# A macaron block on one core: preparation of the first sequences reordered, with a second buffer for the first parts

## What was changed

On VectorE the weight's grid moves from ahead of the first quantization to behind it, with tiles of its own; its turned copy goes through another bank. On TensorE the mask tiles 0 to 7 come first, then the turned rows; copies of the table are used from tile 12 on, not from tile 6. The first parts get a second buffer (every other part), in room that masks 4 and 5 leave; each buffer has semaphores of its own. Norms and the loop over the four parts are regrouped, GpSimd sets the stack's ones ahead of the first part and adds the output bias behind the shift rows, ScalarE takes the bounds' exponential after 11 mask logarithms, not after 14. The first head's shift rows go from the on-chip tile to its stack directly, in four transfers.

```diff
-COPIES, FIRST_COPIED = 3, (6, 2)
+BOUNDS_AT = 10
+COPIES, FIRST_COPIED = 3, (12, 2)
-OUT_GROUP = {1: "a", 2: "a", 4: "a", 5: "a", 6: "a", 7: "a", 3: "b", ...
+OUT_GROUP = {1: "h", 2: "a", 4: "i", 5: "i", 6: "a", 7: "a", 3: "b", ...
...
+        QPN_ODD = big(0, 1536).bitcast(BF16).rearrange("p (a s l) -> p a s l", a=3, s=2)
+        def qpn_of(n, j):
+            return QPN_ODD if n == 0 and j % 2 else QPN
+        KP_ODD = big(2048, 768).bitcast(BF16).rearrange("p (a l) -> p a l", a=3)
+        def kp_of(n, j):
+            return KP_ODD if n == 0 and j % 2 else KP
...
+        def store_name(n, j, q):
+            return f"first_out_{q}{j % 2}" if n == 0 else f"parts_out_{q}"
+        def parts_stored(engine, n):
+            if n == 0:
+                for e in range(2):
+                    engine.wait_ge(s[f"first_out_q{e}"], 16 * QB // 2)
+                    engine.wait_ge(s[f"first_out_k{e}"], K_STORES // 2)
...
 # GpSimd
             pool.wait_ge(s["val_ready"], HALF_TILES)
+            lnm_stored(pool, 1)
+            pool.wait_ge(s["xa_biased"], QB)
+            pool.memset(KT[QK_ROWS:ALL_ROWS, :, :, :], 1.0).then_inc(s["ones_set"], 1)
+            pool.wait_ge(s["ones_set"], 1)
             for j in range(QB):
-                chain(0, j)
+                residue(0, j, "q")
+                lo_part(0, j, "q")
+                residue(0, j, "k")
                 store_q(pool, 0, j)
+                lo_part(0, j, "k")
                 store_k(pool, 0, j)
-                if j == 0:
-                    lnm_stored(pool, 1)
-                    pool.memset(KT[QK_ROWS:ALL_ROWS, :, :, :], 1.0).then_inc(s["ones_set"], 1)
-                    pool.wait_ge(s["ones_set"], 1)
-                start_after(0, j)
             pool.wait_ge(s["zeros_out"], 16 * 3)
-            lnm_stored(pool, 1)
+            lnm_stored(pool, 2)
             load_stack(pool, 0)
             pool.wait_ge(s["bound_copied"], 1)
+            for t in range(T):
+                pool.dma_start(QT[QK_ROWS:ALL_ROWS, 0, :, 128 * t:128 * t + 128],
+                               CB4[T * head_of(0) + t:T * head_of(0) + t + 1, :, :, :]).then_inc(s["first_stack"], 16)
             pool.dma_start(SHIFT_D[0]..., CB4...).then_inc(s["first_out_shift"], 16)
-            load_shift(pool, 0)
+            for j in range(QB):
+                start_after(0, j)
...
 # ScalarE
+                if k == 0 and m == 0:
+                    parts_stored(act, 0)
...
-            lnexp(0, 1, 0)
             for i in range(8):
+                if i in (0, 2):
+                    lnexp(0, 1, i // 2)
                 ln_mask(i)
-                if i == 0:
-                    lnexp(0, 1, 1)
...
-                if i == 13:
+                if i == BOUNDS_AT:
                     first_bound_exp()
...
 # VectorE: the weight's grid (15 operations, w_grid) moved from ahead of grid(0) to here
             grid(0)
+            W, Y, Z, Q, Z8, SAME, GAP, D = (WG[:, i, :] for i in range(8))
+            ...
             first_xd_copy(0)
             first_xd_copy(1)
+            ve.wait_ge(s["w_turned"], 1)
+            w(ve.tensor_scalar(WDT[:, :], R_PS[:, 0:H], 0.5, None, ALU.mult))
...
+            rstd(0, 1, 0)
+            norm(0, 0)
+            norm(0, 1)
             stats1(0, 2)
+            first_xnt(0)
             stats1(0, 3)
-            for e in range(2):
-                rstd(0, 1, e)
-                norm(0, 2 * e)
-                norm(0, 2 * e + 1)
-            first_xnt(0)
             for j in range(QB):
                 first_full(j, "q")
+                hi_part(0, j, "q")
                 first_square(j, "q")
-                hi_part(0, j, "q")
                 if j + 1 < QB:
                     first_xnt(j + 1)
+                if j == 0:
+                    rstd(0, 1, 1)
+                    norm(0, 2)
                 first_full(j, "k")
                 mid_part(0, j, "q")
                 first_square(j, "k")
                 hi_part(0, j, "k")
+                if j == 0:
+                    norm(0, 3)
+                negative(0, j)
                 v_part(0, j)
                 mid_part(0, j, "k")
-                negative(0, j)
                 k_top(0, j)
...
 # TensorE
+            for t in range(8):
+                val(t)
+            turn_xd0(0, 0)
+            turn_xd0(0, 1)
+            val(8)
+            val(9)
+            pe.wait_ge(s["w_grid"], 14)
+            pe.transpose(R_PS[:, 0:H], WG[:, 5, :], IDENT[:, :]).then_inc(s["w_turned"], 1)
+            val(10)
             pe.wait_ge(s["w_grid"], 15)
-            steps = {9: (turn_xd0, 0, 1), 10: (ffn0, 0), 11: (ffn0, 1), 12: (turn_xd0, 2, 3), 13: (ffn0, 2), 14: (ffn0, 3)}
-            for t in range(HALF_TILES):
+            ffn0(0, 0)
+            ffn0(0, 1)
+            steps = {11: (turn_xd0, 2, 3), 12: (ffn0, 2), 13: (ffn0, 3)}
+            for t in range(11, HALF_TILES):
...
-            steps = [(2, turn_xn, 2), (2, project_k, 1), (2, project_v, 1), (2, norms_k, 1), (0, norms_q, 1),
-                     (2, project_q, 2), (1, turn_xn, 3), (1, project_k, 2), (1, project_v, 2), (1, norms_k, 2),
-                     (0, norms_q, 2), (0, project_q, 3), (0, project_k, 3), (0, project_v, 3)]
+            steps = [(0, turn_xn, 0), (0, project_q, 0), (0, turn_xn, 1), (0, project_k, 0), (0, project_v, 0),
+                     (0, project_q, 1), (0, norms_k, 0), (0, norms_q, 0),
+                     (0, project_k, 1), (2, turn_xn, 2), (1, project_v, 1), (0, project_q, 2), (1, norms_k, 1),
+                     (2, norms_q, 1),
+                     (1, project_k, 2), (1, turn_xn, 3), (1, project_v, 2), (0, project_q, 3), (1, norms_k, 2),
+                     (2, norms_q, 2),
+                     (1, project_k, 3), (1, project_v, 3), (0, norms_k, 3), (0, norms_q, 3)]
```

More of the change, by code:

```diff
@@ L43 @@
 K_LOADS = 16 * (2 * len(GROUPS) + 1)
+FIRST_LOADS = 16 * (2 * len(GROUPS) + T)
 CH = 128 // NH
@@ L68 @@
 HALF_TILES = 16
-COPIES, FIRST_COPIED = 3, (6, 2)
-OUT_GROUP = {1: "a", 2: "a", 4: "a", 5: "a", 6: "a", 7: "a", 3: "b", 0: "c", 8: "d", 9: "e", 10: "e", 11: "e",
+BOUNDS_AT = 10
+COPIES, FIRST_COPIED = 3, (12, 2)
+OUT_GROUP = {1: "h", 2: "a", 4: "i", 5: "i", 6: "a", 7: "a", 3: "b", 0: "c", 8: "d", 9: "e", 10: "e", 11: "e",
              12: "e", 13: "f", 14: "f", 15: "g"}
-GROUP_SIZE = {g: list(OUT_GROUP.values()).count(g) for g in "abcdefg"}
+GROUP_SIZE = {g: list(OUT_GROUP.values()).count(g) for g in "abcdefghi"}
 FIRST = dict(stats_ve=(0, 2, 4, 8), centre_ve=9, lnexp_act=10, rstd_ve=12, reduce_ve=14, scales_ve=16,
@@ L183, in macaron_kernel, with k_parts_of, q_parts_of @@
         XNTS = [XNT, OTS[:, :]]
-        Q_PARTS = [QPN[:, a, 0, :] for a in range(3)]
-        K_PARTS = [KP[:, 2 - a, :] for a in range(3)]
+        QPN_ODD = big(0, 1536).bitcast(BF16).rearrange("p (a s l) -> p a s l", a=3, s=2)
[4 more added lines that the diff above has]
+            return KP_ODD if n == 0 and j % 2 else KP
+        def k_parts_of(n, j):
+            return [kp_of(n, j)[:, 2 - a, :] for a in range(3)]
+        def q_parts_of(n, j):
+            return [qpn_of(n, j)[:, a, 0, :] for a in range(3)]
         SQR = XDT[0][:, :].bitcast(BF16).rearrange("p (i l) -> p i l", i=2)
@@ L209, in macaron_kernel @@
         POS = room[:, 46 * LC:47 * LC]
+        WG = room[:, 47 * LC:47 * LC + 8 * H].rearrange("p (i l) -> p i l", l=H)
         TRIG_D = nc.dram_tensor("trig_parts", [2, 3, FUNCS, NH, L], BF16).ap()
@@ L227, in macaron_kernel @@
                 xa_biased xn_ready xn_turned xnt_ready q_psum k_psum v_psum q_f k_f q_sq k_sq
-                q_hi k_hi q_r1 k_r1 q_mid k_mid q_lo k_lo q_neg first_out_q first_out_k first_out_shift first_stack parts_out_q parts_out_k v_ready
+                q_hi k_hi q_r1 k_r1 q_mid k_mid q_lo k_lo q_neg first_out_q0 first_out_q1 first_out_k0 first_out_k1 first_out_shift first_stack parts_out_q parts_out_k v_ready
                 guard_set norms_k k_top norms_q bound_sq bound_exp bound_row bound_turned bound_copied cb_set bound_out
@@ L260, in head_of @@
             return HEAD_ORDER[m % NH]
-        def store_names(n):
-            return ("first_out_q", "first_out_k") if n == 0 else ("parts_out_q", "parts_out_k")
+        def store_name(n, j, q):
[5 more added lines that the diff above has]
+                    engine.wait_ge(s[f"first_out_k{e}"], K_STORES // 2)
+            else:
+                engine.wait_ge(s["parts_out_q"], 16 * QB * n)
+                engine.wait_ge(s["parts_out_k"], K_STORES * n)
         def stack_name(m):
@@ L339, in store_q @@
             engine.dma_start(Q_D[slot_of(n), :, :, j % 2, j:j + ns, :].rearrange("p a s l -> p a (s l)"),
-                         QPN[:, :, 0:ns, :].rearrange("p a s l -> p a (s l)")).then_inc(s[store_names(n)[0]], 16)
+                         qpn_of(n, j)[:, :, 0:ns, :].rearrange("p a s l -> p a (s l)")).then_inc(s[store_name(n, j, "q")], 16)
         def store_k(engine, n, j):
@@ L347, in store_k @@
```

(80 more changed lines are left out.)

## The computation

```python
x = x + 0.5 * ffn(layernorm(x))
x = x + attention(layernorm(x))
x = x + 0.5 * ffn(layernorm(x))

def ffn(x):                      # fp6 grid in blocks of 32, for rows and for the weight
    xq, xs = mx_quantize(x); wq, ws = mx_quantize(weight)
    return (xq * xs) @ (wq * ws).T + bias

def attention(x):                # 16 heads of 8, 512 positions
    scores = q @ k.T / sqrt(8)
    val = sin(pq)*cos(pk) + sin(pk)*cos(pz) + sin(pz)*cos(pq) - threshold   # per head
    mask = sigmoid(val / (temperature + 1e-6))
    scores = scores + 0.3 * log(mask + 1e-6)
    return softmax(scores) @ v @ Wo + bo
```

## Baseline

| | before |
|---|---|
| time, median of 3 runs | 877.73 us (876.89 to 878.03) |
| profiled execution | 877.97 us, span 876.0 us |
| busy share of the span | PE 84%, ACT 76%, DVE 63%, POOL 22% |
| first score matmul (line 1614) starts | 137.93 us |
| first q of the first part is taken from PSUM (line 1437) | 70.63 us |
| last row of bounds is copied (line 1197) ends | 125.9 us |
| granted TensorE clock, 63 to 100 us / 120 to 138 us / 155 to 175 us | 0.70 / 0.50 / 1.00 |

### One profiled run, no edit

The page is one execution under the profiler, slowest core; times in us unless marked ns, Lnnn a source line. Parts: engine busy times, 40 slices in busy tenths (PEclk is TensorE's granted clock), DMA queues, the critical chain, the costliest instruction groups (busy, mean ns, idle before and its releaser), DMA issues.

```text
span 876.0 us, 13047 instructions
## 1 busy us (share of the span) xinstructions
PE 738.6 (84%) x4355; PEld 259.7 (30%) x4355; DVE 556.2 (63%) x1464; ACT 669.2 (76%) x799; POOL 191.0 (22%) x164
## 2 busy tenths in 40 slices
PE   0376626999999999999999999999999998999844
PEld 0043311232333323333333234223321331331234
DVE  8866573866889756899784456885433457432265
ACT  1379654888888788888888888888888887888811
POOL 0305750202353203163240031341200002000011
PEclk9987755999999999999999999999999999999987
DMA  5529497865666674756867538668676555456101
GB/s 148 121 77 370 174 314 248 254 209 160 200 207 198 196 222 138 221 185 165 248 191 231 180 114 234 204 170 247 200 225 186 173 173 173 150 192 208 42 1 53
DMA packets 56071, 162.11 MB, mean 185 GB/s; under 512 B 14121, under 2 KB 24497, under 8 KB 45579
## 3 DMA queue, kind: packets, MB, share of 16 engines
q1 hardware_dynamic: 51740, 154.36, 57.4%
q0 software_dynamic: 1808, 5.94, 2.1%
q10 hardware_dynamic: 2446, 0.89, 0.5%
HBM read 117.87 MB, written 43.29 MB: 184 GB/s over the span
## 4 chain that ended last, share of the span: by engine, by line
PE 53%; DVE 20%; ACT 10%; issue 8%; DMA 6%; POOL 2%; SPq 1%; ACTq 0%; DVEq 0%; POOLq 0%
PE S_PS L1614 19%; PE O_PS L1628 18%; ACT BIG L738 9%; DVE S_PS L1212 5%; PE F_PS L1515 4%; PE R_PS L1637 3%; PE F_PS L1510 2%; DMA PART<-trig_parts 2%; DMA k_parts<-PART 2%; PE P_PS L1552 1%; DVE PART L1114 1%; PE P_PS L1515 1%; DVE SC L1053 1%; DVE XC L1098 1%; DVE BIG L1043 1%
## 5 line engine op out<-in xcount | busy, mean ns | idle before, releaser
L738 ACT ACTIVATE BIG<-S_PS 128x1024 f32<-128x1024 f32 x512 | 508.5, 1023 | 109.9 <-PE S_PS L1614 107.6
L1614 PE MATMUL S_PS<-BIG 98*128 98x512 bf16 x1024 | 311.3, 389 | 37.4 <-DMA BIG<-shift_rows 13.7
L1212 DVE COPY S_PS<-BIG 128x512 f32<-128x512 f32 x256 | 159.6, 687 | 180.7 <-ACT BIG L738 178.5
L1628 PE MATMUL O_PS<-BIG,VX 128*9 128x512 f32 x2048 | 268.4, 597 | 1.2 <-ACT OTS L747 1.2
L1614 PEld LDWEIGHTS S_PS<-BIG 98*128 98x128 bf16 x1024 | 79.2, 98 | 290.7 <-ACT BIG L738 136.1
L572 POOL TENSOR_TENSOR XDT<-PART 128x512 bf16<-128x512 f32 x24 | 28.8, 1201 | 292.9 <-ACT PART L706 292.9
L1628 PEld LDWEIGHTS O_PS<-BIG,VX 128*9 128x9 f32 x2048 | 30.8, 88 | 103.4 <-issue 98.7
L549 POOL TENSOR_TENSOR X<-X,BFH 128x512 f32<-128x512 f32 x16 | 24.0, 1521 | 155.2 <-DVE BIG L1043 120.2
L588 POOL TENSOR_TENSOR PART<-PART 128x512 bf16<-128x512 f32 x32 | 41.5, 1297 | 38.5 <-DVE PART L1120 38.5
L581 POOL TENSOR_TENSOR PART<-PART 128x512 f32<-128x512 f32 x32 | 39.6, 1239 | 42.6 <-DVE PART L1114 41.2
L779 ACT ACTIVATE BIG<-S_PS,TEMP 128x1024 f32<-128x1024 f32 x32 | 34.4, 1111 | 18.1 <-PE S_PS L1801 17.6
(11 more groups left out here) (190 smaller groups left out, 737.8 us busy)
## 6 DMA issues: line engine op xcount, KB each, us to landing
BIG<-ln_masks SPq DMA_DIRECT2D x62, 1024.0 KB, 6.3
ln_masks<-BIG SPq DMA_DIRECT2D x16, 1024.0 KB, 7.1
BIG<-q_parts SPq DMA_DIRECT2D x63, 192.0 KB
BIG<-k_parts SPq DMA_DIRECT2D x63, 144.0 KB
BIG<-q_parts SPq DMA_DIRECT2D x63, 128.0 KB
q_parts<-PART SPq DMA_DIRECT2D x9, 768.0 KB, 3.8
k_parts<-PART SPq DMA_DIRECT2D x18, 384.0 KB, 4.7
BIG<-k_parts SPq DMA_DIRECT2D x63, 96.0 KB
```

The source lines that it names most:

```text
L738: act.activation(E[:, m % 2, j, 2 * pair:2 * pair + 2, :], S_PS[:, pair, :, :], ACT.Exp, scale=LOG_WEIGHT)\
L1212: ve.tensor_copy(S_PS[:, pair, i, :], LNM[:, slot, 2 * pair + i, :]).then_inc(s["seeded"], 1)
L1614: mm = pe.matmul(S_PS[:, pair, i, :], KT[0:ALL_ROWS, slot, K_COL[j], 128 * kb:128 * kb + 128], QT[0:ALL_ROWS, slot, j, :], start=False, st ...
L1628: mm = pe.matmul(O_PS[32 * j:32 * j + HD + 1, :], VX[:, slot_of(n), j, kb, h, :], E[:, m % 2, j, kb, :], start=kb == 0, stop=kb == T - 1)
```

## A guess before measuring

Until the first score at 137.93 us a preparation chain through VectorE, TensorE and transfers was taken as the bound. Gains of 6.5, 3, 6 and 4 us (19.5 us), less 1.5 us, left 18 us: 860 us, range 852 to 869.

## On the chip

About level: a run takes 0.34% less time than it did.

| | before | after |
|---|---|---|
| time, median of 20 runs | 878.65 us (876.15 to 881.82) | 875.0 us (872.72 to 880.09) |
| ratio of the times | | 0.9966, 95% interval 0.995 to 0.9982 |
| profiled execution | 877.97 us, span 876.0 us | 872.85 us, span 871.0 us |
| first q of the first part taken from PSUM | 70.63 us | 64.97 us |
| end of the loop of four parts | 118.91 us | 111.19 us |

By the medians the kernel became 3.65 us faster (by the ratio 0.34%), where 18 us were forecast. The profiled execution after is among the fastest of its 20, so the two spans differ by more (5.0 us) than the medians do. The 20 executions go with the mean granted clock of TensorE: the four fastest (872.72 to 872.85 us) had 0.952 to 0.954, the three slowest (879.82 to 880.09 us) 0.941 to 0.943.

The account below looks back on a forecast made before the run.

Parts of the forecast that it names:

- the sum: Preparation ahead of the first score: gains of 6.5, 3, 6 and 4 us, 19.5 us together, less 1.5 us, leaving 18 us.
- Up to the first q: Preparation ahead of the loop: grid behind quantization with turned rows when ready, about 6.5 us; first half's norms earlier, 3 us.
- an idle stretch: VectorE before the first copy of turned rows: 6.23 us idle, of which the moved grid would fill part.
- Loop of four parts: Loop over the parts: second buffer and regrouped mask tiles remove waits, memset and half the norms enter round one; 6 us net.
- the two waits that were counted: In the loop: 4.11 us for the first q store, taken away, and 4.49 us for the third projection, mostly taken away.
- From the loop's end to the first score: End of preparation: shift rows skip a 6.27 us store for four issues of about 0.5 us, 4 us net; 1.5 us comes back.
- late mask stores: Near the new first score: five mask logarithms follow the bounds, and mask stores share queues with the first stacks; 1.5 us off.
- The way to a slower kernel that the forecast named: First heads: late mask stores delay stacks and masks by more than preparation gains, ending near 882 us; slower had chance 0.04.

## Looking back

### Why the direction was right and the size wrong

The prediction was 18 us faster, 860 us with a range of 852 to 869 us; the kernel became 3.65 us faster (875.0 us, ratio 0.9966, interval 0.995 to 0.9982). That the preparation ahead of the first score is the place, and that it is a chain, held: the first score came 6.4 us earlier. That the time follows the first score held for the traces: 738.1 us lie behind it before, 739.4 us after, and 739.2 to 740.0 us in four of the six variants, but 741.6 and 742.6 us in two. The step that failed is the sum, which took removed waits as gained and priced what moved into their place too low.

**Main cause: most of what the removed waits set free is paid back inside the preparation, by waits that end next and by work that takes longer at its new place.** Of 18 us, 6.4 us arrived at the first score. The missing 11.6 us lie in three steps.

- *Up to the first q: 9.5 us forecast, 5.7 us found.* The forecast moved the weight's grid behind the quantization, to fill an idle stretch at its old length, and the first half's norms ahead of the other statistics. At its new place the grid runs beside GpSimd's bias additions and takes 6.5 us instead of 4.0 us. With the additions started behind the grid it took 4.02 us, and the first q came 1.97 us earlier than with only GpSimd's memset moved, where TensorE's rows ahead of it took as long, but only 0.25 us earlier than in the changed kernel's own trace, where they were faster. The sum also had no term for ScalarE: VectorE now waits 2.07 us for the roots of the first norms (2.07 to 3.27 us in all seven traces with the new order; no such wait before), which stand behind mask sigmoids and a table load. That wait was not tried by itself, so the split of the missing 3.8 us stays open.
- *Loop of four parts: 6 us forecast, 2.1 us found (48.28 to 46.22 us).* A round is counted from the moment one part's q is taken from PSUM to the next part's. Rounds two to four gained 8.2 us, close to the 8.6 us of the two waits that were counted. Up to 1.3 us of that is TensorE's clock: with the same loop and a clock that had fallen, the third round took 11.45 and 11.46 us, not 10.12 us. The first round, for which the forecast left 2.6 us, grew by 6.1 us, and two runs account for nearly all of that. GpSimd's memset (the stack's ones), now at the loop's start, holds VectorE's first cast for 2.07 us; with the memset behind the first stores the first round was that much shorter. The second half's norms, moved into the first round, cost it 3.54 us; with them ahead of the loop again the first q came 2.73 us later and the loop ended 0.94 us earlier. So what they gave at the first q was lost again in the loop. The second buffer itself was worth 0.7 to 1.9 us in the loop, less than half of the 4.11 us wait that was read from the trace: with a single buffer that wait falls into the time in which VectorE waits for turned rows.
- *From the loop's end to the first score: 2.5 us gain forecast (4 us less 1.5 us for late mask stores), 1.4 us loss found.* The first head's shift rows went directly from tile to stack, and the forecast counted only the issues of these transfers. They took 9.05 us on the chain, no less than the store and load through memory that they replace. The logarithms moved behind the bounds send two 1 MB mask stores into the queues just there. With these stores put behind the first stack, direct transfers of the same size landed in 5.1 us instead of 8.9 us, and the stretch from the stack's issue to the first score fell from 13.97 to 10.07 us. The forecast named this and priced it at 1.5 us; it cost 3.9 us. With the shift rows through memory again the stretch was 15.26 us: the direct way is worth 1.3 us, not 4 us.

Against the kernel before, the changed kernel reached ratio 0.9966. With GpSimd's memset moved behind the first stores and nothing else altered the kernel took 872.69 us, ratio 0.9925 (0.9901 to 0.995), about twice the gain; with the bias additions moved as well it took 871.26 us, ratio 0.9924 (0.9907 to 0.9942), so that second move shows in the trace but not in the time. Both are medians of four runs, and the traces show less of it: with the memset moved the first score came 0.7 us earlier, with both moved 2.3 us. The end of the preparation gave nothing in time when mended alone: with the two mask stores later the first score came 1.7 us earlier, the third head then waited 4.01 us for its shift rows, and the kernel took 875.43 us. The masks have to be stored somewhere, and the queues are full around the first heads (busy 0.88 from 118 to 132 us in the changed kernel, 0.85 from 140 to 180 us).

The way to a slower kernel that the forecast named, late mask stores that cost the first heads more than the preparation gains, did not come about as a whole, but it is the mechanism of the third step.

Left open: the 1.4 us that the traces show behind the first score; why TensorE's rows ahead of the first q were slower in some traces than in others of the same code, by up to 2 us at the first q; and the place of the bounds' exponential among the logarithms and TensorE's order of mask tiles, which were not tried by themselves.

### What to carry to other kernels

A wait read from the trace is an upper bound for what removing it brings: ask which wait ends next in the same place, as a second buffer that removed a 4.11 us wait was worth 0.7 to 1.9 us. When work moves on one of VectorE and GpSimd, lay the other's timeline beside it at the new place, and price the operations there, not at their old length. A shorter path for a small transfer brings little while the queues are full (1.3 us of 4 us here), so look at what else is issued then. And before a difference of 1 to 2 us between two traces is put down to an edit, compare the clock and the rows of the stretches that the edit doesn't touch.

### What the runs showed of the hardware

A small VectorE operation that ran beside long work of GpSimd was held until that work ended. In the changed kernel the statistics' addition on 4 elements per partition, 0.17 us elsewhere, took 5.66 us beside the output bias on GpSimd and the short memset behind it (to 129.21 us):

```profile
123.58 5.66 DVE L961 TENSOR_SCALAR VE<-MV 128x4 f32<-128x4 f32 x1
```

```profile
123.76 4.95 POOL L578 TENSOR_TENSOR X<-X,BO 128x512 f32<-128x512 f32 x4
```

A cast was held by a memset (2.49 us for 0.43 us); in another trace, where the memset began ahead of it, the statistics' addition before the cast was held instead (3.42 us for 0.17 us). GpSimd's additions took 9.08 us instead of 4.94 us beside VectorE's quantization and grid, and 9.01 us beside the quantization alone. The profile counts the held time as busy.

The Trainium skill, page "SBUF — State Buffer", section "Who interferes with whom", says that VectorE and GpSimd share a pair of ports under an exclusive lock, and that of two operations that both want it the second one blocks fully until the first is done. These rows agree: 2.49 us with the memset in the way, 0.43 us with it moved.

Transfers of 2 KB landed in 8.9 us with mask stores in the queues and in 5.1 us with two of those stores later, though they were issued by another engine. The Trainium skill, page "DMA: Bandwidth & Descriptors", section "Issuing engines are not separate DMA queues", says that transfers interleave on the same 16 engines whichever engine starts them, and these rows agree.

TensorE's granted clock moved the same matmuls between two traces: the third part's k projection took 1.02 us at a granted clock of 1.00 (2.4 GHz) and 1.91 us where it had fallen to 0.50 (1.2 GHz).
